# A pairwise bilinear kernel: batch rows laid out 16 to a partition, and y stored in 62 chunks instead of 64

## The diff under test

SBUF row p now holds batch rows 16p to 16p + 15, one for each tile, instead of rows p, 128 + p, and so on. The y of one SBUF row is then one stretch of 16 x 496 pairs in memory, and it is stored in 62 stores of 128 pairs (8 fills), which run across the ends of tiles. The ring still has three chunks, of 128 pairs each. An x row of SBUF gets 16 unused numbers behind its 2048. The loads of x follow the new order of rows.

```diff
-STORES = 4
-CHUNK = PAIRS // STORES
+STORES = 62
+CHUNK = TILES * PAIRS // STORES
+CHUNK_FILLS = CHUNK // FILL
 RING = 3
+X_GAP = 16
...
-        x_sb = sbuf("x_sb", [ROWS, X_BUFS, F * D], fp32)
+        x_sb = sbuf("x_sb", [ROWS, X_BUFS, F * D + X_GAP], fp32)
...
+        x_rows_of = x.rearrange("t p f -> (t p) f").rearrange("(p t) f -> p t f", t=TILES)
+        y_rows_of = y.rearrange("t c p e -> (t p) (c e)").rearrange("(p t) (q e) -> p (t q) e", t=TILES, e=D)
...
-                sp.dma_start(x_sb[:, tile % X_BUFS, :], x[tile, :, :]).then_inc(x_loaded[tile % X_BUFS], 16)
-
-            def store(tile, c):
-                last = ((c + 1) * CHUNK - 1) // FILL
-                by_vector = PLACE["products", tile, last]
+                sp.dma_start(x_sb[:, tile % X_BUFS, 0:F * D], x_rows_of[:, tile, :]).then_inc(x_loaded[tile % X_BUFS], 16)
+
+            def store(n):
+                tile, fill = divmod((n + 1) * CHUNK_FILLS - 1, FILLS)
+                by_vector = PLACE["products", tile, fill]
                 sp.wait_ge(freed[by_vector % SLOTS], by_vector // SLOTS + 1)
-                r = (tile * STORES + c) % RING
-                sp.dma_start(y[tile, c, :, :], in_ring(r * CHUNK, CHUNK)).then_inc(stored[r], 16)
+                r = n % RING
+                sp.dma_start(y_rows_of[:, n * CHUNK:(n + 1) * CHUNK, :],
+                             in_ring(r * CHUNK, CHUNK).rearrange("p (q e) -> p q e", e=D)).then_inc(stored[r], 16)
...
-        def wait_for_ring(engine, tile, fill, waited):
-            for c in range(fill * FILL // CHUNK, ((fill + 1) * FILL - 1) // CHUNK + 1):
-                use, r = divmod(tile * STORES + c, RING)
-                if use > 0 and (tile, c) not in waited:
-                    waited.add((tile, c))
-                    engine.wait_ge(stored[r], 16 * use)
+        def wait_for_ring(engine, n):
+
+            chunk, at = divmod(n, CHUNK_FILLS)
+            use, r = divmod(chunk, RING)
+            if use > 0 and at == 0:
+                engine.wait_ge(stored[r], 16 * use)
...
-                    nc.gpsimd.dma_start(x_sb[lo:hi, buf:buf + X_BATCH, :], x[tile:tile + X_BATCH, lo:hi, :].rearrange(
-                        "t p f -> p t f")).then_inc(pair_loaded[buf // X_BATCH], 16)
+                    nc.gpsimd.dma_start(x_sb[lo:hi, buf:buf + X_BATCH, 0:F * D],
+                                        x_rows_of[lo:hi, tile:tile + X_BATCH, :]).then_inc(
+                                            pair_loaded[buf // X_BATCH], 16)
```

More of the change, by code:

```diff
@@ L63 @@
 assert X_BUFS == 2 * X_BATCH and TILES % X_BATCH == 0
-assert FILLS * FILL == PAIRS and CHUNK * STORES == PAIRS
+assert FILLS * FILL == PAIRS and CHUNK * STORES == TILES * PAIRS and CHUNK_FILLS * FILL == CHUNK
 def first_pair(i):
@@ L78, in runs @@
         out.append((at, end))
[L79 to L90, removed]
         at = end
@@ L165, in load_x @@
             def load_x(tile):
-                sp.dma_start(x_sb[:, tile % X_BUFS, :], x[tile, :, :]).then_inc(x_loaded[tile % X_BUFS], 16)
-            def store(tile, c):
-                last = ((c + 1) * CHUNK - 1) // FILL
-                by_vector = PLACE["products", tile, last]
+                sp.dma_start(x_sb[:, tile % X_BUFS, 0:F * D], x_rows_of[:, tile, :]).then_inc(x_loaded[tile % X_BUFS], 16)
+            def store(n):
+                tile, fill = divmod((n + 1) * CHUNK_FILLS - 1, FILLS)
+                by_vector = PLACE["products", tile, fill]
                 sp.wait_ge(freed[by_vector % SLOTS], by_vector // SLOTS + 1)
-                r = (tile * STORES + c) % RING
-                sp.dma_start(y[tile, c, :, :], in_ring(r * CHUNK, CHUNK)).then_inc(stored[r], 16)
-            sp.dma_start(x_sb[:, 0, 0:HEAD * D], x[0, :, 0:HEAD * D]).then_inc(x_head_loaded, 16)
+                r = n % RING
+                sp.dma_start(y_rows_of[:, n * CHUNK:(n + 1) * CHUNK, :],
+                             in_ring(r * CHUNK, CHUNK).rearrange("p (q e) -> p q e", e=D)).then_inc(stored[r], 16)
+            sp.dma_start(x_sb[:, 0, 0:HEAD * D], x_rows_of[:, 0, 0:HEAD * D]).then_inc(x_head_loaded, 16)
             load_w(0)
-            sp.dma_start(x_sb[:, 0, HEAD * D:], x[0, :, HEAD * D:]).then_inc(x_loaded[0], 16)
+            sp.dma_start(x_sb[:, 0, HEAD * D:F * D], x_rows_of[:, 0, HEAD * D:]).then_inc(x_loaded[0], 16)
             for g in range(1, len(w_loaded)):
@@ L181, in _ @@
                 load_x(tile)
-            for tile in range(TILES):
-                for c in range(STORES):
-                    store(tile, c)
+            for n in range(STORES):
+                store(n)
             for r in range(RING):
-                sp.wait_ge(stored[r], 16 * len(range(r, TILES * STORES, RING)))
+                sp.wait_ge(stored[r], 16 * len(range(r, STORES, RING)))
         @block.tensor
@@ L266, in _ @@
         def _(dve):
-            waited = set()
             for n, (kind, tile, which) in enumerate(ORDER):
@@ L275, in _ @@
                 wait_for_fill(dve, n)
[L276 to L280, removed]
+                nth = tile * FILLS + which
+                wait_for_ring(dve, nth)
+                place = nth % (RING * CHUNK_FILLS) * FILL
+                for lo, hi in runs(which * FILL, (which + 1) * FILL, PAIRS):
+                    last = nc.vector.tensor_tensor(in_ring(place + lo % FILL, hi - lo), in_psum(n % SLOTS, lo, hi),
+                                                   right_factors(tile, lo, hi), ALU.mult)
                 last.then_inc(freed[n % SLOTS], 1)
@@ L290, in load_words @@
             def load_words(rows, n):
-                nc.gpsimd.dma_start(words[0:rows, n, :, :], x[0:X_BATCH, 0:rows, 0:D].rearrange(
-                    "t p f -> p t f")).then_inc(words_loaded[n], 16)
+                nc.gpsimd.dma_start(words[0:rows, n, :, :], x_rows_of[0:rows, 0:X_BATCH, 0:D]).then_inc(words_loaded[n], 16)
             load_words(SHIFT, 0)
```

## What the kernel has to compute

```python
# inputs (2048, 32, 64), W (496, 64, 64)
idx_i, idx_j = np.triu_indices(32, k=1)
vi = inputs[:, idx_i, :]
vj = inputs[:, idx_j, :]
vidots = jnp.einsum('bpd,pde->bpe', vi, W)
return vidots * vj
```

## Where the time went without the edit

| | before |
|---|---|
| time, median of 3 runs (lowest to highest) | 675.35 us (674.98 to 675.65) |
| profiled execution: own time / span of its trace | 674.27 us / 672.5 us |
| VectorE (DVE) busy | 596.2 us, 89%, 992 instructions |
| TensorE (PE) busy, matmul | 580.3 us, 86%, 3136 instructions |
| ScalarE (ACT) busy | 98.1 us, 15% |
| DMA, all queues | 13058 packets, 285.44 MB, mean 424 GB/s |
| HBM read / written | 24.91 MB / 260.05 MB |
| VectorE idle ahead of the products, most of it until | 58.1 us, a store 43.4 us |

### Profiler output for the unedited kernel

The page is one execution under the profiler, slowest core; times in us unless marked ns, Lnnn a source line. Parts: engine busy times, 40 slices in busy tenths (PEclk is TensorE's granted clock), DMA queues, the critical chain, the costliest instruction groups (busy, mean ns, idle before and its releaser), DMA issues.

```text
span 672.5 us, 7566 instructions
## 1 busy us (share of the span) xinstructions
PE 580.3 (86%) x3136; PEld 318.1 (47%) x3136; DVE 596.2 (89%) x992; ACT 98.1 (15%) x97; POOL 8.2 (1%) x17
## 2 busy tenths in 40 slices
PE   4989997899988998899997999879997989999960
PEld 3554453545435454454544545354453644545430
DVE  1989998899989999799997999789997989999990
ACT  2111110111101111020111102111020111102000
POOL 0000000000000000000000000000000000000000
PEclk9999999999999999799998999989999899999995
DMA  8999999999999999999999999999999999999997
GB/s 348 433 431 435 431 420 428 427 439 430 422 433 428 431 437 418 415 434 432 430 419 432 430 430 436 403 435 430 430 424 424 431 434 424 437 429 430 428 436 333
DMA packets 13058, 285.44 MB, mean 424 GB/s; under 512 B 1616, under 2 KB 1632, under 8 KB 2144
## 3 DMA queue, kind: packets, MB, share of 16 engines
q1 hardware_dynamic: 11088, 272.37, 94.9%
q0 software_dynamic: 1936, 12.59, 4.5%
HBM read 24.91 MB, written 260.05 MB: 424 GB/s over the span
## 4 chain that ended last, share of the span: by engine, by line
DMA 68%; DVE 26%; PE 2%; issue 1%; ACT 0%; DVEq 0%
DMA y<-ring 68%; DVE ring L279 26%; PE psum L208 1%; DMA x_sb<-x 1%; PE psum L193 0%; ACT x_t L263 0%; ACT x_t L261 0%; ACT x_t L262 0%; DVEq L250 0%; DVEq L111 0%
## 5 line engine op out<-in xcount | busy, mean ns | idle before, releaser
L279 DVE TENSOR_TENSOR ring<-psum,x_sb 128x256 f32<-128x256 f32 (+14 forms) x992 | 596.2, 676 | 58.1 <-DMA y<-ring 43.4
L208 PE MATMUL psum<-w_sb,x_t 64*128 64x512 f32 (+7 forms) x2880 | 545.3, 497 | 63.0 <-DVE ring L279 46.8
L208 PEld LDWEIGHTS psum<-w_sb,x_t 64*128 64x128 f32 x2880 | 290.0, 190 | 300.4 <-DVE ring L279 234.1
L261 ACT COPY x_t<-psum 128x1024 f32<-128x1024 f32 x32 | 32.4, 1012 | 523.7 <-PE psum L193 523.7
L193 PEld LDWEIGHTS psum<-ident,x_sb 128*128 128x128 f32 x256 | 28.1, 143 | 31.8 <-DVE ring L279 25.4
L193 PE MATMUL psum<-ident,x_sb 128*128 128x128 f32 x256 | 35.8, 284 | 7.2 <-DMA x_sb<-x 5.5
L262 ACT COPY x_t<-psum 64x1024 f32<-64x1024 f32 x32 | 32.3, 1009 | 0.4
L263 ACT COPY x_t<-psum 64x1024 f32<-64x1024 f32 x32 | 32.1, 1004 | 0.4
L301 POOL DMA_DIRECT2D x_sb<-x x9 | 6.2, 691 | 489.7 <-DVE ring L279 489.7
L261 ACT ACT_TABLE_LOAD x1 | 1.3, 1283 | 0.7 <-PEq L318 0.7
L291 POOL DMA_DIRECT2D words<-x x2 | 1.3, 628 | 0.3 <-issue 0.3
## 6 DMA issues: line engine op xcount, KB each, us to landing
y<-ring SPq DMA_DIRECT2D x64, 3968.0 KB, 17.9
x_sb<-x POOLq DMA_DIRECT2D x3, 2048.0 KB, 30.0
x_sb<-x POOLq DMA_DIRECT2D x3, 2016.0 KB, 31.5
w_sb<-w SPq DMA_DIRECT2D x4, 1024.0 KB, 12.6
x_sb<-x SPq DMA_DIRECT2D x3, 1024.0 KB, 24.5
w_sb<-w SPq DMA_DIRECT2D x2, 1280.0 KB, 19.2
w_sb<-w SPq DMA_DIRECT2D x1, 768.0 KB, 7.7
x_sb<-x SPq DMA_DIRECT2D x1, 544.0 KB, 4.6
```

What stands on the lines that cost most here:

```text
L208: product = nc.tensor.matmul(in_psum(slot, lo, hi), x_t[rows, entry(LEFT[lo], h), :], w_sb[rows, col:col + (hi - lo) * D], start=True, sto ...
L261: nc.scalar.copy(x_t[:, same, :], turned)
L279: last = nc.vector.tensor_tensor(in_ring(at + lo - first, hi - lo), in_psum(n % SLOTS, lo, hi), right_factors(tile, lo, hi), ALU.mult)
```

## Expected

The prediction took the 16 DMA engines writing y to bound the kernel. From 675.35 us it took 0.1 us for fewer packets and 0.7 us for a freer ring, giving 674.5 us, range 669.5 to 682 us.

## Measured

New time over old: 1.0021, so close to no change.

| | before | after |
|---|---|---|
| time, median of 18 runs (lowest to highest) | 675.38 us (674.98 to 676.06) | 676.62 us (675.92 to 677.66) |
| ratio, 95% interval | | 1.0021 (1.0014 to 1.0028) |
| profiled execution: own time / span | 674.27 / 672.5 us | 676.34 / 674.6 us |

What follows compares the result with a forecast made beforehand.

Steps and rivals of the forecast that it cites:

- The 16 DMA engines bound the kernel: Mid-run, the DMA engines writing y are busy 1.00 of the time at 429 GB/s; slack only at the two ends.
- 256 fewer packets save 0.1 us: Stores of y: 128 rows x 62 packets instead of x 64, at an estimated 8 ns each over 16 engines, 0.1 us.
- A freer ring is worth 0.7 us: Ring of y chunks: without straddling fills up to three stores can queue, so the queue runs short less; 0.7 us saved.
- The last store is 3% longer, which full engines hide: End of the kernel: the last store of y grows 3%, counted as costing nothing because the engines are full.
- Memory addresses may collide: Writes of y: rows 2,031,616 B apart may collide, rate falling from 429 to 422 GB/s, 686 us; slower overall had chance 0.28.

## Looking back

### Why the prediction was wrong

The prediction was 674.5 us, a little faster; measured was 676.62 us, 1.24 us slower than before. That lies inside the stated range of 669.5 to 682 us, but the range was wide enough for either direction, and the prediction did not have the mechanism that set the time. Step by step:

- **"The 16 DMA engines bound the kernel": right.** They were busy 1.00 of the middle at 429 GB/s before and 1.01 at 431 GB/s after.
- **"256 fewer packets save 0.1 us": right in sign and order of size.** The work of an engine fell from 670.0 to 669.5 us. With twice as many stores of half the size, an engine's work rose to 676.1 us, which puts the price at 13 ns a packet, 0.2 us for 256, where the prediction had 8 ns.
- **"A freer ring is worth 0.7 us": this step failed.** No row gave the 0.7 us. VectorE idled 39.6 us for stores instead of 43.4 us, and the engines were full already. With the old wait for a place in the ring put back alone, the changed kernel took 675.97 us, 1.0009 of before (1.0000 to 1.0018), not more than the 676.62 us of the full change.
- **"The last store is 3% longer, which full engines hide": this is where the loss was missed.** The sum treated 16 engines as one that ends when its work is done. A store has landed when its last engine has. The last engine of the 16 finished 2.4 us behind their mean in the kernel before and 4.8 us behind in the one after, while the mean came 0.8 us earlier. The last end moved by +1.6 us in the profiled executions, and the medians by +1.24 us.
- **"Memory addresses may collide", the named way to slower: wrong.** The new order of rows with the old stores of 124 pairs took 674.78 us, 0.9995 of before (0.9986 to 1.0004), at 430 GB/s in the middle.

The main cause, then: with y stored in 62 chunks of 128 pairs, one DMA engine ends 4.8 us behind the mean of the 16, where the last one ended 2.4 us behind before. What singles it out can be followed in the packets. In both kernels one engine falls behind the others by 0.26 to 0.27 us a store, almost throughout. It is brought forward again by a few of the loads of x: of the six loads of x that fetch two tiles each, three are issued in two parts, rows 0 to 125 and rows 126 and 127, and the engine gains on the others at each of these cut loads. Its position against the mean of the 16, in us, where + is behind the mean:

```
                            kernel before   kernel after
just before the 1st cut load     +1.1           +1.3
just before the 2nd              +1.6           +2.9
just before the 3rd              +0.9           +3.2
just after the 3rd               -2.4           +0.7
```

With its steady slip taken out, the three cut loads put that engine forward by 3.2, 4.2 and 4.3 us in the kernel before, and by 2.3, 3.0 and 3.6 us in the one after: about 1 us less each time. The engine leaves the last of them 3.1 us worse off, and from there falls behind again in both kernels. At 640 us it stands at about +1.5 us in the kernel before, where another engine, at +2.5 us, is the last; in the kernel after it stands at about +4.5 us and is itself the last. The new row order with 124-pair chunks had it at -1.8 us after the third cut load, near the kernel before; 128-pair chunks with the old wait had it at +0.1 us. So, as far as one traced execution of each kernel shows, it is mostly the chunks of 128 pairs, and less the rows or the wait, that weaken the relief.

That this balance sets the time, and is no accident of one trace, two changes of it show in the medians. With none of the six loads cut the changed kernel took 682.69 us, 1.0106 of before (1.0091 to 1.0122), although it then issues 240 fewer packets; the same engine was alone for the last 8 us. With all six cut it took 675.90 us, where the kernel before, cut alike, took 676.21 us. The lags themselves are known from one profiled execution of each kernel. Over the eight kernels the profiled execution's own time is the last engine's end plus 2.6 to 3.1 us.

The Trainium skill, "DMA: Bandwidth & Descriptors", section "Why a DMA increments its semaphore by 16 and not by 1", says that a DMA runs on up to 16 engines which finish independently, and that only the full 16 means landed. The trace agrees: 16 closing packets for each store, spread over 7.2 us in the last one (from 2.4 us ahead of the mean to 4.8 behind). The same section says that a GpSimd-issued copy whose rows 16 does not divide may get the rounded-up number of rows on each engine. By that, an estimate, 126 rows give the last engine 6 rows where 15 have 8. The traces do not name engines, so no run here shows which rows are the slow engine's. Two rows of two tiles less are 4 packets of 8 KB at 0.31 us, 1.2 us a load, an estimate; the slow engine gained 2.3 to 4.3 us at a cut load and 0.4 to 0.9 us at one that is not cut, so this can be a part of the relief at most.

Open: why 128-pair chunks get about 1 us less relief from a cut load. Stores of half the size have twice the packets as well (678.97 us, lag 3.4 us) and did not settle it. Four or five cut loads, or a cut at another row, were not tried.

### What to carry to other kernels

Where the DMA engines are full, a sum over their mean is not enough: look at how the share falls in the last microseconds, and take the last engine, not the mean. A DMA share of 0.04 to 0.08 that lasts for microseconds, as at the end here, is one engine of 16, and a saving on the others does not reach the time. A load balance tuned by small cuts belongs to the packet sizes it was tuned with: change the stores, and it has to be set anew before the change is judged.

### What the runs showed of the hardware that I had not expected

- One DMA engine of the 16 is slowed as long as TensorE works. In the kernel after, its 32,768 B packets mostly took 1,232 to 1,282 ns, where the others' mostly took 1,213 ns. In the kernels before and after, its long run of such packets ends at 650 us, about when TensorE has done its last matmul (650.8 us after) and 4 us before VectorE stops, and then it keeps pace. What slows it is open, and no run here rules out that it is the recording of the trace.
- The work of the engines does not simply go by the number of cut loads: with all six cut it was 1.3 us more in the kernel before and 1.7 us more in the changed one, and with none cut it was 1.3 us more in the changed one, 670.9 us. That last kernel took 6.1 us longer.
- The first part of x, 544 KB, landed faster in the new order of rows. The lines are those of the kernel before, the one after, and the row order alone; the last number is us from issue to landing.

```profile
x_sb<-x SPq DMA_DIRECT2D x1, 544.0 KB, 4.6
```

```profile
x_sb<-x SPq DMA_DIRECT2D x1, 544.0 KB, 3.8
```

```profile
x_sb<-x SPq DMA_DIRECT2D x1, 544.0 KB, 3.8
```

The first store was issued at 22.4 instead of 24.3 us, and at 22.6 us with the row order alone. The changed kernel's last engine did not end sooner for it.
